# Order of turns in the node loop, a later edge tanh, and paired units in the last loop of a two-layer GNN kernel

**Profiler page.** The page is one execution under the profiler, slowest core; times in us unless marked ns, Lnnn a source line. Parts: engine busy times, 40 slices in busy tenths (PEclk is TensorE's granted clock), DMA queues, the critical chain, the costliest instruction groups (busy, mean ns, idle before and its releaser), DMA issues.

```text
span 2695.3 us, 56917 instructions
## 1 busy us (share of the span) xinstructions
PE 2222.6 (82%) x12878; PEld 1775.3 (66%) x12878; DVE 2116.5 (79%) x9938; ACT 2084.8 (77%) x6438; POOL 1195.3 (44%) x1489
## 2 busy tenths in 40 slices
PE   3888878889888888888888888888888888688985
PEld 2777757666666666766666666666666666576764
DVE  6777779998999999878777777776888887466664
ACT  2778859998999999876666666667888888477775
POOL 0000046766776765033333333320666661066665
PEclk9888879999999999888888878889999999699897
DMA  5232224444444444334444444443677774366663
GB/s 169 86 100 89 70 73 129 142 124 131 134 140 125 142 126 139 103 119 128 135 134 131 135 133 136 136 130 101 178 198 193 193 198 133 85 163 163 165 161 92
DMA packets 441327, 361.19 MB, mean 134 GB/s; under 512 B 273621, under 2 KB 428528, under 8 KB 441028
## 3 DMA queue, kind: packets, MB, share of 16 engines
q1 hardware_dynamic: 409591, 327.13, 40.0%
q0 software_dynamic: 31584, 32.51, 6.0%
HBM read 220.67 MB, written 161.66 MB: 142 GB/s over the span
## 4 chain that ended last, share of the span: by engine, by line
ACT 39%; PE 38%; DVE 13%; issue 8%; DMA 1%; SPq 1%; DVEq 0%; POOL 0%; ACTq 0%; POOLq 0%
PE q L1097 21%; ACT node_h L906 9%; PE tp L1092 8%; ACT ut L894 6%; ACT node_a L899 4%; PE tp L1251 4%; ACT node_u L920 3%; ACT e_h L906 2%; ACT ud L928 2%; ACT edge_u L920 2%; PE q L1303 2%; ACT edge_h L906 2%; ACT sums L1029 1%; ACT L1082 1%; DVE sums L1754 1%
## 5 line engine op out<-in xcount | busy, mean ns | idle before, releaser
L894 ACT COPY ut<-tp 97x512 f32<-97x512 f32 (+1 forms) x836 | 464.6, 588 | 202.5 <-PE tp L1092 200.9
L1251 PE MATMUL tp<-ut,ident 97*128 97x512 f32 x1074 | 546.3, 646 | 0.0
L899 ACT ACTIVATE node_a<-q,rstd_all 128x96 f32<-128x96 f32 x1568 | 406.7, 347 | 70.8 <-PE q L1097 70.0
L1092 PE MATMUL tp<-ident,node_a 128*97 128x128 f32 x1568 | 260.2, 291 | 166.5 <-ACT ut L894 164.2
L1733 DVE SCALAR_TENSOR_TENSOR node_x<-q,rstd_all,node_x 128x96 f32<-128x96 f32 x784 | 243.7, 311 | 168.3 <-PE q L1097 168.3
L1097 PE MATMUL q<-w,ut 97*128 97x96 f32 x2354 | 316.9, 278 | 37.3 <-ACT ut L894 36.4
L1092 PEld LDWEIGHTS tp<-ident,node_a 128*97 128x97 f32 x1568 | 199.9, 172 | 203.7 <-ACT ut L894 161.1
L1251 PEld LDWEIGHTS tp<-ut,ident 97*128 97x128 f32 x1074 | 205.5, 205 | 179.8 <-issue 179.8
L906 ACT ACTIVATE node_h<-node_x,node_nb,rstd_all 128x96 f32<-128x96 f32 x784 | 304.3, 478 | 24.8 <-DVE node_nb L1662 24.4
L1097 PEld LDWEIGHTS q<-w,ut 97*128 97x128 f32 x2354 | 290.8, 194 | 49.3 <-ACT ut L894 44.6
L1097 PE MATMUL q<-w1z,ut 97*128 97x96 f32 x1962 | 283.1, 289 | 44.5 <-ACT ut L894 44.5
(11 more groups left out here) (289 smaller groups left out, 4586.7 us busy)
## 6 DMA issues: line engine op xcount, KB each, us to landing
node_x<-in_x_dram SPq DMA_DIRECT2D x392, 192.0 KB, 3.3
out_dram<-node_o SPq DMA_DIRECT2D x196, 192.0 KB
sum_tab<-sums SPq DMA_DIRECT2D x98, 192.0 KB, 1.9
hs<-h_src SPq DMA_DIRECT2D x98, 192.0 KB, 3.2
xd<-src_rows SPq DMA_DIRECT2D x25, 512.0 KB, 3.9
z_src<-edge_a SPq DMA_DIRECT2D x49, 196.0 KB, 2.9
z_dst<-ad SPq DMA_DIRECT2D x49, 196.0 KB, 3.0
zs<-z_src SPq DMA_DIRECT2D x49, 196.0 KB, 2.5
```

What stands on the lines that cost most here:

```text
L894: nc.scalar.copy(ut[0:n, k if to is None else to, :], TPS[k][0:n, :]).then_inc(ready.sem, 1)
L899: i = nc.scalar.activation(to[:, g, 0:D], qv(k, g), ACT.Tanh, scale=scale[:, g:g + 1])
L1092: i = pe.transpose(TPS[k][0:n, g * P:(g + 1) * P], rows[:, g, :], ident[:, :])
L1251: pe.matmul(TPS[0][:, :], ident[0:DA, :], ut[0:DA, 0, :], start=True, stop=True)
```

**Old kernel.**

- median of three runs: 2701.15 us
- the profiled execution: its own time, its span: 2697.05 us, 2695.3 us
- mean granted TensorE clock: 0.911
- busy: PE, DVE, ACT, POOL: 82%, 79%, 77%, 44%
- 800 to 1100 us (nodes and first edge layer): PE, DVE, ACT busy; granted clock: 261.94, 277.79, 280.39 us of 300; 1.00
- 1950 to 2150 us (nodes and gathering of rows): the same: 170.49, 169.78, 169.99 us of 200; 1.00
- 2500 to 2695 us (last loop): the same: 147.41, 113.11, 131.71 us of 195; 0.86
- chain of work that ended last: ACT 39%, PE 38%, DVE 13%, issue 8%

**Task.**

```python
h = relu(layernorm(x))
x = x + gcn(h)                       # two layers: h@W, sum over edges and self, tanh, layernorm, *g + be
h = relu(layernorm(x))
concat = [h[src], h[dst], edge_attr]
gates    = sigmoid(concat @ W_e + b_e)
messages = softplus(concat @ W_n + b_n)
h_new = segment_sum(gates * messages, dst, 100000)
return x + (h + h_new / max(edge_count, 1))     # the layer returns h + h_new/edge_count
```

**Change tried.** Three things. On TensorE and ScalarE the node unit's second-norm rows (`a2`, turned into `tp3`, product `q3`) come ahead of the rows of the new unit (`tp1`, `q1`). The `e2` unit's first product and its tanh are issued one step later than its turn, and the copy between them early in that step; the spare matmuls are 4 instead of 2 beside `e2`, and 1 instead of 2 in the steps without an edge layer; `count_even` goes to the end of ScalarE's step. In the last loop ScalarE does tanh, abs and exp of two units, and then ln of both; VectorE does both units' messages and sums behind that; the tiles `eg3`, `ex3`, `ln3`, `msg3` have two buffers each.

```diff
+        def paired(u):
+            if u.number == EU - 1:
+                return [u]
+            return [u - 1, u] if u.c % 2 else []
...
# ScalarE, copies of a node unit, and the step
             def node_copies(t):
+                if (t - 4).within(NU):
+                    copy_ut(0, DA, node.s_tp3, node.s_ut3, t - 4, 4)
+                if (t - 2).within(NU):
+                    copy_ut(1, DA, node.s_tp2, node.s_ut2, t - 2)
                 if t.within(NU):
                     copy_ut(0, DA, node.s_tp1, node.s_ut1, t)
-                if (t - 2).within(NU):
-                    copy_ut(1, DA, node.s_tp2, node.s_ut2, t - 2)
-                if (t - 4).within(NU):
-                    copy_ut(0, DA, node.s_tp3, node.s_ut3, t - 4, 4)
...
-            def tanh2(t):
+            def first_copies2(t):
                 if t.within(EU + 1):
                     copy_ut(2, DZ, e2.s_tp1, e2.s_ut1, t)
+            def tanh2(t):
+                if t.within(EU + 1):
                     tanh(e2.a2[:, t.slot], 2, fct2[:, t.slot, :, 1], e2.s_q1, e2.s_a2, t, 1 if t.number == EU else G)
...
                 relu_x(node, s, NU)
+                first_copies2(b - 1)
                 node_second(s - 1)
+                tanh2(b - 1)
                 relu_x(edge, a, EU)
-                count_even(s - 1)
                 node_out(s)
...
                 edge_tanhs(a)
-                tanh2(b)
+                count_even(s - 1)
# ScalarE, last loop
+                if (u - 2).exists:
+                    act.wait_ge(s_gt3.sem, s_gt3.upto(u - 2))
+                for b in range(2):
+                    i = nc.scalar.activation(eg3[u.c % 2][:, 2 * b:2 * b + 2, :], q[:, b, :, 0:D], ACT.Tanh, scale=0.5)
...
-                nc.scalar.activation(ex3[:], ab3[:], ACT.Exp, scale=-1.0).then_inc(s_ea3.sem, 1)
+                nc.scalar.activation(ex3[u.c % 2][:], ab3[:], ACT.Exp, scale=-1.0).then_inc(s_ea3.sem, 1)
                 if (u + 1).within(EU):
                     copy_rows(u + 1)
-                act.wait_ge(s_ea3.sem, s_ea3.upto(u))
-                nc.scalar.activation(ln3[:], ex3[:], ACT.Ln, bias=1.0).then_inc(s_ln3.sem, 1)
+                for v in paired(u):
+                    act.wait_ge(s_ea3.sem, s_ea3.upto(v))
+                    nc.scalar.activation(ln3[v.c % 2][:], ex3[v.c % 2][:], ACT.Ln, bias=1.0).then_inc(s_ln3.sem, 1)
# TensorE
             def node_turns(t):
-                c, a1 = node, t - 2
+                c, a1, a2 = node, t - 2, t - 4
+                if a2.within(NU):
+                    pe.wait_ge(c.s_a2_std.sem, c.s_a2_std.upto(a2))
...
+                    turn(c.a2[:, a2.slot], 0, DA, c.s_tp3)
...
             def node_products(t):
                 c, a2 = node, t - 4
+                if a2.within(NU):
+                    pe.wait_ge(c.s_ut3.sem, c.s_ut3.upto(a2))
                 if t.within(NU):
...
                     turn(c.u[:, t.c % 2], 0, DA, c.s_tp1)
...
+                    product(1, w1z, c.s_q3, of=4)
                 if t.within(NU):
                     pe.wait_ge(c.s_ut1.sem, c.s_ut1.upto(t))
...
                     product(0, w0, c.s_q1)
...
                     turn(e2.u[:, t.c % 2], 2, DZ, e2.s_tp1, m)
+            def product2(t):
+                if t.within(EU + 1):
                     pe.wait_ge(e2.s_ut1.sem, e2.s_ut1.upto(t))
...
                 elif (s - S2).within(EU):
-                    busy(s, 2)
+                    busy(s, 4)
                 elif s.within(NU):
-                    busy(s, 2)
+                    busy(s, 1)
+                product2(t - 1)
                 node_turns(s)
# VectorE, last loop
+                units = [u] if fix else paired(u)
+                for v in [] if fix else units:
+                    k = v.c % 2
...
+                    dve.wait_ge(s_ln3.sem, s_ln3.upto(v))
...
-                    dve.scalar_tensor_tensor(out=msg[:], in0=eg3[:], scalar=1.0, in1=ab3[:],
+                    dve.scalar_tensor_tensor(out=msg3[k][:], in0=eg3[k][:], scalar=1.0, in1=mx3[:],
                                              op0=ALU.add, op1=ALU.mult).then_inc(s_gt3.sem, 1)
...
+                for v in units:
...
+                        running_sum(sums3, fct3, msg3[v.c % 2], v, s_sum3)
...
```

More of the change, by code:

```diff
@@ L345, in build @@
         hd3, sums3 = xd, sums
-        eg3, ab3, ex3, ln3 = edge.u[:, 0, :, 0:D], node.h[:, 0], edge.z, node.h[:, 1]
+        eg3 = [edge.u[:, k, :, 0:D] for k in range(2)]
+        ex3 = [edge.z, node.x[:, 0]]
+        ln3 = [node.x1[:, k] for k in range(2)]
+        msg3 = [node.x1[:, 2 + k] for k in range(2)]
+        ab3, mx3 = node.h[:, 0], node.h[:, 1]
+        def paired(u):
+            if u.number == EU - 1:
+                return [u]
+            return [u - 1, u] if u.c % 2 else []
         firsts, masked, masked2 = (msg[:, :, :].rearrange("p g d -> p (g d)")[:, k * P:(k + 1) * P]
@@ L1008, in copies2 @@
                     copy_ut(3, DA, e2.s_tp3, e2.s_ut3, t - 2)
+            def first_copies2(t):
+                if t.within(EU + 1):
+                    copy_ut(2, DZ, e2.s_tp1, e2.s_ut1, t)
             def tanh2(t):
                 if t.within(EU + 1):
-                    copy_ut(2, DZ, e2.s_tp1, e2.s_ut1, t)
                     tanh(e2.a2[:, t.slot], 2, fct2[:, t.slot, :, 1], e2.s_q1, e2.s_a2, t, 1 if t.number == EU else G)
@@ L1068, in step3 @@
                     "p (b f) -> p b f", b=2)[:, :, 0:4 * D].rearrange("p b (g f) -> p b g f", g=2)
+                if (u - 2).exists:
+                    act.wait_ge(s_gt3.sem, s_gt3.upto(u - 2))
+                for b in range(2):
+                    i = nc.scalar.activation(eg3[u.c % 2][:, 2 * b:2 * b + 2, :], q[:, b, :, 0:D], ACT.Tanh, scale=0.5)
+                i.then_inc(s_tanh3.sem, 1)
                 if (u - 1).exists:
[L1070 to L1073, removed]
+                    act.wait_ge(s_ea3.sem, s_ea3.upto(u - 1))
                 for b in range(2):
@@ L1077, in step3 @@
                 act.wait_ge(s_abs3.sem, s_abs3.upto(u))
-                nc.scalar.activation(ex3[:], ab3[:], ACT.Exp, scale=-1.0).then_inc(s_ea3.sem, 1)
+                if (u - 2).exists:
+                    act.wait_ge(s_ln3.sem, s_ln3.upto(u - 2))
+                nc.scalar.activation(ex3[u.c % 2][:], ab3[:], ACT.Exp, scale=-1.0).then_inc(s_ea3.sem, 1)
                 if (u + 1).within(EU):
                     copy_rows(u + 1)
-                act.wait_ge(s_ea3.sem, s_ea3.upto(u))
-                nc.scalar.activation(ln3[:], ex3[:], ACT.Ln, bias=1.0).then_inc(s_ln3.sem, 1)
+                for v in paired(u):
+                    act.wait_ge(s_ea3.sem, s_ea3.upto(v))
+                    nc.scalar.activation(ln3[v.c % 2][:], ex3[v.c % 2][:], ACT.Ln, bias=1.0).then_inc(s_ln3.sem, 1)
             run_steps(act, step3, SEGMENTS3)
@@ L1130, in node_turns @@
             def node_turns(t):
-                c, a1 = node, t - 2
[L1132 to L1135, removed]
+                c, a1, a2 = node, t - 2, t - 4
+                if a2.within(NU):
+                    pe.wait_ge(c.s_a2_std.sem, c.s_a2_std.upto(a2))
+                    if (t - 1).within(NU):
+                        pe.wait_ge(c.s_ut1.sem, c.s_ut1.upto(t - 1))
+                    elif (a2 - 1).exists:
+                        pe.wait_ge(c.s_ut3.sem, c.s_ut3.upto(a2 - 1))
+                    turn(c.a2[:, a2.slot], 0, DA, c.s_tp3)
                 if a1.within(NU):
@@ L1141, in node_products @@
                 c, a2 = node, t - 4
+                if a2.within(NU):
+                    pe.wait_ge(c.s_ut3.sem, c.s_ut3.upto(a2))
+                if t.within(NU):
+                    pe.wait_ge(c.s_relu.sem, c.s_relu.upto(t))
+                    pe.wait_ge(c.s_u.sem, c.s_u.upto(t))
+                    if not a2.within(NU) and (t - 1).exists:
+                        pe.wait_ge(c.s_ut1.sem, c.s_ut1.upto(t - 1))
+                    turn(c.u[:, t.c % 2], 0, DA, c.s_tp1)
+                if a2.within(NU):
+                    if (a2 - 1).exists:
+                        pe.wait_ge(c.s_x1.sem, c.s_x1.upto(a2 - 1))
+                    product(1, w1z, c.s_q3, of=4)
                 if t.within(NU):
                     pe.wait_ge(c.s_ut1.sem, c.s_ut1.upto(t))
[L1144 to L1149, removed]
                     if (t - 3).exists:
@@ L1152, in node_products @@
                     product(0, w0, c.s_q1)
[L1153 to L1157, removed]
             def node_second(t):
@@ L1228, in first2 @@
                         pe.wait_ge(e2.s_a2.sem, e2.s_a2.upto(t - 1))
-                    product(2, w1e, e2.s_q1, m)
+                    product(2, w1e, e2.s_q1, 1 if t.number == EU else G)
             def fetch(s):
@@ L1247, in busy @@
                     pe.wait_ge(node.s_ut1.sem, node.s_ut1.upto(s - 1))
-                if (s - 5).exists:
-                    pe.wait_ge(node.s_ut3.sem, node.s_ut3.upto(s - 5))
                 for _ in range(n if s.number != 0 else 0):
@@ L2027, in step3 @@
```

(40 more changed lines are left out.)

**Effect.** Run time went up by 16.6%.

The changed kernel takes 3150.75 us, median of four runs (3140.8 to 3153.45), against 2699.45 us before in the same session: 1.166 times as long (95% interval 1.1625 to 1.1695), 451 us more. The profiled execution took 3153.45 us, with a span of 3151.7 us and a mean granted clock of 0.808 (0.911 before).

A forecast was written before the change was run, and what follows sets the result against it. Beside `e2` ScalarE's waits, then VectorE, were to set the step; in the last loop, held products stop TensorE working ahead. 2701 - 95 (`e2`) - 25 (node order) + 95 (last loop) = 2676 us, range 2600 to 2750.

The forecast's parts named there:

- e2: The layer beside which some 49 steps take 650 us; a step was to fall from 13.3 to 11.4 us, gaining 95.
- Issuing product and tanh a step later takes that off ScalarE's order: Beside `e2`: turn, copy, product and tanh at a step's end leave ScalarE's order, where its waits cost 4 us a step.
- The two more spare matmuls lift the clock: Beside `e2`: two more spare matmuls raise the clock from 0.84, part of the 95 us gain expected over 49 steps.
- Turning the second-norm rows first lets VectorE's product row come earlier: Node rows, where nodes run with gathering and all engines are at 85%: the new order gains 25 us.
- Nothing on the search steps: Search steps: the new order of the node rows was expected to gain nothing there.
- Both halves of `q` stay held until the pair's ln and messages are done, so TensorE no longer works ahead: Last loop: a pair takes 15.6 us at the high clock against 13.1; with lower clock in part, 95 us lost.

**Why the prediction was wrong.**

The forecast was 2676 us: 95 us gained beside `e2`, 25 us by the node order, 95 us lost in the last loop. The kernel took 3150.75 us. The main cause lies beside `e2`, where 95 us were to be gained and 158 us were lost: four spare matmuls instead of two, with the later product behind them, at a granted clock that fell from 0.84 to 0.71 instead of rising. With two spare matmuls there (and two in the steps without an edge layer) `e2` fell from 822 to 662 us; with the product back in its own step and all four kept, to 731 us. The second part is the paired last loop, 126 us longer than before in its stretch; 128 us, in that loop alone, were left in a kernel (2812.29 us) that had the order of the node rows, the place of `count_even` and the spare matmuls beside `e2` as before. The third is the node order: with the old order, gathering fell from 480 to 401 us and the first edge layer from 827 to 786, 120 us together. The search's 56 us came back only when the old order and the old place of `count_even` were put back together; either of the two alone keeps it long (382 and 375 us against 328 before).

- *"Issuing product and tanh a step later takes that off ScalarE's order"*, which was to bring the step to 11.4 us, gave no time. With the later product and tanh alone, the kernel took 0.9995 of its time before (0.9975 to 1.0015). ScalarE's two waits went from 116.4 and 70.5 us to 86.6 and 96.6 us in 600, almost the same sum. TensorE's idle time in these 600 us did fall, from 110 to 74 us, but its granted clock fell too, from 0.85 to 0.77, and about the same work kept it busy for 526 us instead of 490. Steps of 11.4 us did come, where the kernel before took 12.6 us even at the high clock, but they took turns with steps of 15 to 16 us at a mean clock of 0.64 to 0.76. So the sum failed by holding the clock at its old level or better. How much the later product would gain at a steady clock, and why the clock fell with it, stays open.
- *"The two more spare matmuls lift the clock"* failed, and their price was not in the sum. The mean clock beside `e2` was 0.71 with four and 0.78 with two. From first to last instruction the spare matmuls of a step took 5.2 us with four and 2.7 us with two; the 2.5 us between are 122 us in 49 steps. That leaves about 38 of the 160 us, which go with the lower clock of the other work; this split is an estimate, since the 5.2 us hold the clock too. TensorE became the limit (89% busy). The later product made it worse, since it stood behind the spare matmuls. With it back in its own step and all four kept, steps at the high clock throughout took 12.8 us, hardly more than the 12.6 us of the kernel before with two, and steps at a mean clock of 0.70 took 16.9 us: there the loss lay in the clock.
- *"Turning the second-norm rows first lets VectorE's product row come earlier"*, 25 us, failed. The new unit's rows now wait for the copy of the second-norm rows, so the first product, its tanh and the next product come later. Gathering steps that ran wholly at the high clock took 7.9 us against 7.25 before, and most others ran partly at the low clock: 8.73 us on average. TensorE's wait for ScalarE's tanh ahead of the next product rose from 14.5 us in 380 to 62.2 us in 450. That the longer wait also brought the lower clock is shown only in so far as both went when the old order came back (clock 0.98). View: waits of TensorE, 1900 to 2280 us before, then 2150 to 2600 us after.

```profile
PE q L1097 <- ACT node_a L899: 14.5, 52, 0.3
...
PE q L1118 <- ACT node_a L910: 62.2, 51, 1.2
```

- *"Nothing on the search steps"* was wrong by 56 us. Shown is that the new order and the late `count_even` each suffice for it, and that with both as before the single spare matmul costs nothing (330 us). The traces show two different losses: in the middle of the search, steps of 10.8 us (clock 0.98) and 13.1 us (0.76) took turns before, 12.0 us on average; in the changed kernel all took 13.7 us although the clock was mostly 0.87, and with the old order alone 13.6 us at 0.75. So the schedule itself is slower in the first, at about the same mean clock, and the second mostly lacks the steps at the high clock. Why was not taken apart: in the code TensorE's fetch waits for the count of the fetch before it, so a late count can hold TensorE up, but this is argued.
- *"Both halves of `q` stay held until the pair's ln and messages are done, so TensorE no longer works ahead"* was right of the last loop, and only the size was off: 126 us instead of 95. A pair took 18.6 us (446.6 / 24) where 15.6 us at the high clock, or 17.1 with the low clock in part (13.1 + 95 / 24), were expected. In one pair of the trace (2855.93 to 2875.20 us), the second unit's products were there 14.0 us after the first message, where the prediction put 10, and the rest took 5.3 us, where it put 5.6: TensorE's part was set too short. The low clock came in every pair (means of 0.72 to 0.82, 0.79 over the loop, 0.91 before), not in part of them, and the first unit's bias matmul took 2.92 us instead of 1.55. The saved loads are real: 48 fewer, 1.28 us each, are 61 us, and ScalarE's busy time fell from 2084.8 to 2023.9 us. But ScalarE was not the limit any more. Letting the products go before ln gave 44 us back, and the stop went to VectorE's copy behind the sums; with that copy ahead too, turns waited for the loads, and the loop took 414 us. So the held products are one of several waits that pairing brings; how the rest divides between those waits and the clock stays open.

For a table switch, the Trainium skill ("ScalarE: Activation LUTs", section "What ACT_TABLE_LOAD costs") gives about 1.28 us for the load and about 1.38 us for a drain. The trace agrees on the load (1.28 us), but shows no drain in this loop: the load begins 0.02 us behind the copy ahead of it and the ln 0.01 us behind the load. By the figures of the Trainium skill two switches a pair would be worth 5.3 us, an estimate. The loads of this trace make them worth 2.56 us of ScalarE's time.

**What to carry to other kernels.**

An engine's wait is not a price. Before a part is moved, follow who waits for whom once round the step, and test the part alone: of two gains expected here, one came out at nothing (the later product) and the other as a loss of 120 us (the node order). Where TensorE's clock moves, price a step at both levels, since a denser schedule can lose to the clock what it gains in order. Batching two units to save a mode change makes every buffer between them be held longer; count the buffers first, on the producer's side above all, and the loads too. Spare matmuls were work on the path here, since a product stood behind them, and more of them did not buy the clock.

**What the runs showed of the hardware.**

More work on TensorE did not bring the higher of its clock levels (2.4 GHz). Beside `e2`, at 82% busy the mean granted clock was 0.84; with four spare matmuls a step instead of two, the order changed and the product later, it was 89% and 0.71; in gathering it was 86% and 1.00. Without any change to the spare matmuls, issuing one product a step later took it from 0.85 to 0.77 in 600 us, with 74 us of TensorE idle instead of 110. What a level is worth shows in steps with the same four spare matmuls, the product in its own step: 12.8 us at 1.00 throughout, 16.9 us at a mean of 0.70. Why the lower level was granted more often, no run here shows.
